# A product-key memory layer: the DMA sums start from copies made by ScalarE, similarities in single-pass pieces, second turn's rows ahead of the loop

### What does this kernel compute?

```python
q = (x @ Wq).reshape(b, n, HEADS, DIM) * DIM ** (-0.5)
sim = jnp.einsum('pbnhd,pkhd->pbnhk', q_pk, pk_keys)        # scores of the two halves, 64 each
scores, idx = jax.lax.top_k(sim, PK_TOPK)                   # 16 of each half
score = scores[0][..., :, None] + scores[1][..., None, :]   # 256 sums
final_scores, pk_idx = jax.lax.top_k(score, FINAL_TOPK)     # 16 of them
final_scores = jax.nn.softmax(final_scores, axis=-1)
k = jnp.einsum('bnhk,bnhkd->bnhd', kv_scores, keys_table[ind])
v = jnp.einsum('bnhk,bnhkd->bnhd', kv_scores, values_table[ind])
sim = jnp.where(causal, jnp.einsum('bihd,bjhd->bhij', q, k), neg)
out = jnp.einsum('bhij,bjhd->bhid', jax.nn.softmax(sim, axis=-1), v)
return out.transpose(0, 2, 1, 3).reshape(b, n, HEADS * DIM) @ Wo
```

### What does the change do?

Five things, all within the memory layer. ScalarE copies the first rows into zdma (fill), and the DMA that GpSimd issues adds the second rows from DRAM; the DMA that brought the second rows is gone. The query and the keys of the attention are split into a high and a low part stacked on the 128 partitions, and each fp32 similarity matmul becomes two fp32r ones. The shifted rows of turn 1 are made before the loop instead of in turn 0. The attention's slots and the projection of values move one slot back, combine of the candidates from x = 14 to x = 15. Some semaphores are merged.

```diff
-    ATT = [dict(sim=11 + 4 * it, peak=12 + 4 * it, exp=14 + 4 * it, turn=15 + 4 * it, copy=16 + 4 * it, out=17 + 4 * it,
-                add=18 + 4 * it) for it in range(TT)]
+    ATT = [dict(sim=12 + 4 * it, peak=13 + 4 * it, exp=15 + 4 * it, turn=16 + 4 * it, copy=17 + 4 * it, out=18 + 4 * it,
+                add=19 + 4 * it) for it in range(TT)]
...
-        ks = sb("ks", [P, 2, S])
-        qs = sb("qs", [P, B, S])
+        ks = sb("ks", [P, 2, S], F32R)
+        qs = sb("qs", [P, B, 2, S], F32R)
...
-            def fetch_spread(n, half):
-
-                sp.wait_ge(s["stored"], 32 * (n + 1))
-                if n:
-                    sp.wait_ge(s["product"], (n - 1) * JT + 2 * last_of[half] + 2)
-                src = twice_d[n % 2].rearrange("(s q) h t -> s q h t", s=4)[:, 2 * half:2 * half + 2].rearrange("s q h t -> s (q h t)")
-                sp.dma_start(zdma[:, 2 * half:2 * half + 2].rearrange("p q h t -> p (q h t)"),
-                             src.unsqueeze(0).broadcast_to([NK // 2, 4, 4 * S])).then_inc(spread_in[half], 16)
...
             def sum_by_dma(n, half):
 
-                pool.wait_ge(first_in[n % 2], 16 * (n // 2 + 1))
-                pool.wait_ge(spread_in[half], 16 * (n + 1))
-                G.dma_start(zdma[:, 2 * half:2 * half + 2].rearrange("p q h t -> p q (h t)"),
-                            first[:, n % 2].rearrange("p h t -> p (h t)").unsqueeze(1).broadcast_to([P, 2, 2 * S]),
-                            accum_op=ALU.add).then_inc(summed[half], 16)
+                pool.wait_ge(s["doubled"], 16 * (n + 1))
+                pool.wait_ge(s["filled"], 4 * n + 2 * half + 2)
+                src = twice_d[n % 2].rearrange("(s q) h t -> s q h t", s=4)[:, 2 * half:2 * half + 2].rearrange("s q h t -> s (q h t)")
+                G.dma_start(zdma[:, 2 * half:2 * half + 2].rearrange("p q h t -> p (q h t)"),
+                            src.unsqueeze(0).broadcast_to([NK // 2, 4, 4 * S]), accum_op=ALU.add).then_inc(summed[half], 16)
 
             combine(0)
             offsets(0)
             combine(1)
+            offsets(1)
             for n in range(N):
                 for x in range(TWINS):
-                    if n + 1 < N:
-                        if x == 3:
-                            offsets(n + 1)
-                    if x == 2:
+                    if x == 3 and 0 < n < N - 1:
+                        offsets(n + 1)
+                    if x == (2 if n else 3):
                         sum_by_dma(n, 0)
                     if x == 9:
                         sum_by_dma(n, 1)
-                    if x == 14 and n + 2 < N:
+                    if x == 15 and n + 2 < N:
                         combine(n + 2)
...
+                query = qs[:, b, hd % 2, it * P:w]
                 if it:
-                    T.matmul(to[:, 0:w - P], qs[:, b, it * P:w], ks[:, hd % 2, 0:w - P], start=True, stop=True)
-                T.matmul(to[:, w - P:w], qs[:, b, it * P:w], ks[:, hd % 2, w - P:w], start=True, stop=False)
+                    T.matmul(to[:, 0:w - P], query, ks[:, 0, 0:w - P], start=True, stop=False)
+                    T.matmul(to[:, 0:w - P], query, ks[:, 1, 0:w - P], start=False, stop=True)
+                T.matmul(to[:, w - P:w], query, ks[:, 0, w - P:w], start=True, stop=False)
+                T.matmul(to[:, w - P:w], query, ks[:, 1, w - P:w], start=False, stop=False)
                 T.matmul(to[:, w - P:w], identb[:], cmask[:], start=False, stop=True).then_inc(s["sim"], 1)
...
-            warm_up(nc, k, 44)
+            warm_up(nc, k, 30)
+            turn_fin(1)
+            warm_up(nc, k, 20)
...
-                        if jp == 11:
+                        if jp == 12:
                             for x in range(TT):
                                 value_project(m, x)
...
-                    if jp == 8 and n + 1 < N:
+                    if jp == 8 and 0 < n < N - 1:
                         turn_fin(n + 1)
...
+            def fill(n, half, i):
+
+                if n and i == 0:
+                    act.wait_ge(s["product"], (n - 1) * JT + 2 * last_of[half] + 2)
+                act.wait_ge(first_in[n % 2], 16 * (n // 2 + 1))
+                A.activation(zdma[:, 2 * half + i], first[:, n % 2], ACT.Copy).then_inc(s["filled"], 1)
+
             def copy_query(n):
 
                 act.wait_ge(s["qready"], n // B // 2 * B + n % B + 1)
-                A.activation(qs[:, n % B, :], X[:], ACT.Copy, scale=D ** -0.5).then_inc(s["qcopy"], 1)
+                for part in range(2):
+                    A.activation(qs[0:D, n % B, part, :], X[part * D:(part + 1) * D, :], ACT.Copy, scale=D ** -0.5).then_inc(s["qcopy"], 1)
+
+            def high_keys(m):
+
+                act.wait_ge(s["kready"], 2 * m + 1)
+                for part in (1, 0):
+                    A.activation(ks[part * D:(part + 1) * D, 0, :], Y[D:P, :], ACT.Copy).then_inc(s["khigh"], 1)
...
             copy_scores(1)
             sums(0)
+            copy_turned(1)
+            sums(1)
+            for i in range(2):
+                fill(0, 0, i)
             exps(0)
...
+                        if jp == LAG + 3:
+                            high_keys(m)
...
+                    if jp in (9, 10):
+                        fill(n, 1, jp - 9)
+                    if jp in (26, 27) and n + 1 < N:
+                        fill(n + 1, 0, jp - 26)
...
-                rows = slice(m // B % 2 * D, (m // B % 2 + 1) * D)
-                V.tensor_tensor(ks[rows, m // B % 2, :], Y[rows, :], kvs[D:P, :], ALU.mult).then_inc(s["kready"], 1)
+                V.tensor_tensor(Y[D:P, :], Y[D:P, :], kvs[D:P, :], ALU.mult).then_inc(s["kready"], 1)
+
+            def low_keys(m):
+
+                e.wait_ge(s["kready"], 2 * m + 1)
+                e.wait_ge(s["khigh"], 2 * m + 2)
+                V.tensor_tensor(ks[0:D, 1, :], Y[D:P, :], ks[D:P, 0, :].bitcast(F32), ALU.subtract).then_inc(s["kready"], 1)
+
+            def low_query(n):
+
+                t = n // B // 2 * B + n % B
+                for part in range(2):
+                    e.wait_ge(s["qcopy"], 2 * t + part + 1)
+                    V.scalar_tensor_tensor(qs[D:P, n % B, part, :], X[part * D:(part + 1) * D, :], D ** -0.5,
+                                           qs[0:D, n % B, part, :].bitcast(F32), ALU.mult, ALU.subtract).then_inc(s["qlow"], 1)
...
+            bounded(1, 0)
             for n in range(N):
...
+                        if jp == LAG + 1 and m // B % 2 == 0:
+                            low_query(m)
                         if jp == LAG + 2:
                             scale_keys(m)
-                        if jp == 12:
+                        if jp == LAG + 4:
+                            low_keys(m)
+                        if jp == 13:
                             scale_values(m)
...
-                        if jp == 6:
+                        if jp == 6 and n:
                             bounded(n + 1, 0)
```

More of the change, by code:

```diff
@@ L837, in memory_turns @@
         s = {x: sem(x) for x in (
-            "xturned", "xhigh", "xlow", "zinv", "zleft", "pool", "scores", "sscopy",
-            "ranked", "cands", "offsets", "zexp", "fin", "abturned", "abcopy", "added_z", "exp", "weight",
-            "product", "kvcopy", "qready", "qcopy", "zrow", "zrcopy", "zbcast", "kready", "vproj", "vready",
+            "xturned", "xhigh", "xlow", "zinv", "zleft", "pool", "scores", "sccopy",
+            "ranked", "cands", "offsets", "zexp", "fin", "abturned", "doubled", "added_z", "exp", "weight",
+            "product", "kvcopy", "qready", "qcopy", "qlow", "zrow", "zrcopy", "khigh", "kready", "vproj", "vready",
             "sim", "peaked", "prob", "probt", "ptcopy", "attout", "added", "dve",
-            "stored", "second_in0", "second_in1", "second_in2", "first_in0", "first_in1", "spread_in0", "spread_in1", "summed0", "summed1")}
+            "stored", "second_in0", "second_in1", "second_in2", "first_in0", "first_in1", "filled", "summed0", "summed1")}
         first_in = (s["first_in0"], s["first_in1"])
         second_in = (s["second_in0"], s["second_in1"], s["second_in2"])
-        spread_in = (s["spread_in0"], s["spread_in1"])
         summed = (s["summed0"], s["summed1"])
@@ L884, in store @@
                 j = n % 2
-                sp.wait_ge(s["abcopy"], n + 1)
+                sp.wait_ge(s["sccopy"], 2 * n + 2)
                 if n >= 2:
@@ L890, in store @@
                     for half in range(2):
-                        sp.wait_ge(spread_in[half], 16 * (n - 1))
+                        sp.wait_ge(summed[half], 16 * (n - 1))
                 sp.dma_start(rows_d[j], abt[:]).then_inc(s["stored"], 16)
-            def store_twice(n):
-                j = n % 2
-                sp.dma_start(twice_d[j], abt[A_ROWS:A_ROWS + DMA_ROWS].unsqueeze(1).broadcast_to([DMA_ROWS, 2, S])).then_inc(s["stored"], 16)
+                sp.dma_start(twice_d[j], abt[A_ROWS:A_ROWS + DMA_ROWS].unsqueeze(1).broadcast_to([DMA_ROWS, 2, S])).then_inc(s["doubled"], 16)
```

(55 more changed lines are left out.)

### Where does the old version spend its time?

One profiled execution on the slowest core, in us unless ns is written; L12 is line 12 of the kernel. 1 busy time (PEld: TensorE's weight loads), 2 busy tenths in 40 slices (PEclk: granted clock), 3 DMA queues, 4 the chain that ended last, 5 costly groups with the idle time before them and its releaser, 6 DMA issues. The chain is left out here.

```text
span 773.1 us, 10388 instructions; the slowest of 8 cores (761.5 to 773.1 us)
## 1 busy us (share of the span) xinstructions
PE 722.1 (93%) x3172; PEld 425.6 (55%) x3172; DVE 576.1 (75%) x1631; ACT 437.6 (57%) x790; POOL 557.4 (72%) x436
## 2 busy tenths in 40 slices
PE   7988939699989999999999999999999999999887
PEld 6936914354545455555555555555555555556564
DVE  7886538487868787978788888888887977673665
ACT  7522136475746666666656565757574766563554
POOL 1530188878978988898989798979988999750610
PEclk7798969899999999999999999999999999999999
DMA  8300296969896898789878987898789686730000
GB/s 229 113 1 1 99 271 154 260 165 271 229 303 157 273 265 281 198 249 299 251 247 199 342 200 261 211 336 221 230 242 307 186 272 165 260 55 1 1 2 14
DMA packets 30489, 151.15 MB, mean 195 GB/s; under 512 B 4981, under 2 KB 5564, under 8 KB 19138
## 3 DMA queue, kind: packets, MB, share of 16 engines
q1 hardware_dynamic: 21730, 116.94, 43.4%
q0 software_dynamic: 8704, 33.56, 23.7%
HBM read 111.42 MB, written 5.51 MB: 151 GB/s over the span
## 5 line engine op out<-in xcount | busy, mean ns | idle before, releaser
L983 POOL TENSOR_TENSOR k_zw<-k_first,k_second 128x1024 f32<-128x1024 f32 x192 | 461.4, 2548 | 3.7 <-DMA k_second<-rows_all 2.1
L1045 PE MATMUL bank<-k_zw,k_table 128*128 128x512 f32 x768 | 374.6, 608 | 17.3 <-ACT k_kvs L1241 13.9
L1397 DVE SCALAR_TENSOR_TENSOR k_zw<-k_zw,bank_twin 128x1024 f32<-128x1024 f32 x192 | 231.8, 1214 | 53.9 <-ACT bank_twin L1229 53.1
L1229 ACT ACTIVATE bank_twin<-k_zw 128x1024 f32<-128x1024 f32 x192 | 196.7, 1025 | 119.9 <-POOL k_zw L983 60.7
L1045 PEld LDWEIGHTS bank<-k_zw,k_table 128*128 128x128 f32 x768 | 137.3, 193 | 140.3 <-issue 122.2
L1045 PE MATMUL bank<-k_zdma,k_table 128*128 128x512 f32 x256 | 126.9, 599 | 0.0
L1397 DVE SCALAR_TENSOR_TENSOR k_zdma<-k_zdma,bank_twin 128x1024 f32<-128x1024 f32 x64 | 77.5, 1211 | 14.5 <-ACT bank_twin L1229 13.9
L1229 ACT ACTIVATE bank_twin<-k_zdma 128x1024 f32<-128x1024 f32 x64 | 65.3, 1020 | 14.0 <-DMA k_zdma<-k_first 7.7
L1045 PEld LDWEIGHTS bank<-k_zdma,k_table 128*128 128x128 f32 x256 | 46.4, 190 | 46.9 <-issue 43.5
L990 POOL DMA_DIRECT2D k_zdma<-k_first x32 | 38.9, 1215 | 31.0 <-DMA k_zdma<-rows_twice 29.7
L1128 PEld LDWEIGHTS bank<-k_vp,k_pt 128*128 128x128 f32 x300 | 42.9, 191 | 28.7 <-issue 28.7
(11 more groups left out here) (315 smaller groups left out, 907.1 us busy)
## 6 DMA issues: line engine op xcount, KB each, us to landing
k_second<-rows_all SPq DMA_DIRECT2D x48, 1024.0 KB, 10.8
k_zdma<-rows_twice SPq DMA_DIRECT2D x32, 1024.0 KB, 6.9
k_zdma<-k_first POOLq DMA_DIRECT2D x32, 1024.0 KB, 9.6
k_table<-in_table SPq DMA_DIRECT2D x8, 2048.0 KB, 15.7
k_first<-rows_all SPq DMA_DIRECT2D x16, 512.0 KB, 8.6
rows_all<-k_abt SPq DMA_DIRECT2D x16, 256.0 KB, 2.0
rows_twice<-k_abt SPq DMA_DIRECT2D x16, 64.0 KB, 9.5
wtab<-in_w_tables SPq DMA_DIRECT2D x1, 288.0 KB, 2.9
```

The lines of the kernel that those rows point to most:

```text
L983: G.tensor_tensor(zw[:, i % RING], first[:, n % 2], second[:, i % len(BY_POOL)].unsqueeze(1).broadcast_to([P, 2, S]), ALU.add).then_inc(s[ ...
L1045: T.matmul(KV[:], table[:, hd % 2, jp, :], sums_of(n, x % TWINS)[:, jp % 2], start=jp == 0, stop=jp == JT - 1).then_inc(s["product"], 1)
L1229: A.activation(k["twin"][x % 2][:], sums_of(n, i), ACT.Exp).then_inc(s["exp"], 1)
L1397: V.scalar_tensor_tensor(sums_of(n, i).rearrange("p h t -> p (h t)"), sums_of(n, i).rearrange("p h t -> p (h t)"), -SHIFT, k["twin"][x % 2 ...
```

### What were the times without the change?

| what | value |
|---|---|
| time, median of 3 executions (lowest, highest) | 778.64 us (773.93, 782.66) |
| the profiled execution's own time | 774.95 us |
| its span on the slowest core | 773.1 us |
| TensorE busy | 722.1 us (93%) |
| VectorE busy | 576.1 us (75%) |
| GpSimd busy | 557.4 us (72%) |
| ScalarE busy | 437.6 us (57%) |
| DMA moved | 151.15 MB, mean 195 GB/s |
| spans of the 8 cores | 761.5 to 773.1 us |
| mean granted TensorE clock of the 8 cores | 0.966 to 0.984 |

### What was predicted before the run?

The prediction took TensorE as the bound in the turns and summed 778.6 - 8 (similarities) - 4 (start) + 8 (new waiting) = 775 us, range 761 to 790.

### What happened to the run time?

Change in run time: +10.0%.

The changed kernel takes 856.15 us (median of 4) against 779.26 us for the kernel before: ratio 1.0996, 95% interval 1.0931 to 1.1061. It is slower by some 77 us, far outside the range that was given.

A forecast was written before the change was run, and what follows sets the result against it.

The forecast's parts named there:

- the GpSimd wait for the fills fits its slack: In the turns: GpSimd's waiting for ScalarE's copies of the first rows was claimed to fit its spare time; no us counted.
- Less DMA traffic gives nothing, since TensorE waits for none: Whole kernel: moving less data by DMA was claimed to save nothing, because TensorE waits for no DMA.
- The early rows: At the start: making the second turn's rows ahead removes TensorE's 9.5 us wait, with ScalarE's added work counted 4 us less.
- The similarities: In each turn: split 384- and 256-column similarities save 0.5 us, narrow ones stay; 8 us less over 15 turns.
- The new waits: Before each turn's first softmax: ScalarE's four 1.02 us fills and key copies add 0.5 us a turn, 8 us in all.
- The strongest way to the other side: In 15 turns: ScalarE's fills and key copies come late, 1.5 us more each, 797 us; slower by over 1% had 0.22.

### Why was the prediction wrong?

It said 775 us and no change as likely as a gain; measured were 856.15 us against 779.26 us.

**The main cause: ScalarE's fills stand too late in its list.** The new sums make a loop that did not exist: ScalarE copies the first rows, GpSimd may issue the adding DMA only then, and ScalarE's own exponential of twin 12 needs what that DMA brings. Twin 12 is one of the four that the DMA adds. In the changed kernel GpSimd waits 124.8 us in all for the copies, ScalarE 77.6 us for the DMA, and TensorE 60.2 us for softmaxes, 56.7 us of it for the one that stands behind that exponential. With the new sums alone put into the kernel before, it took 854.45 us (one run); with the same instructions and only two of the copies moved from slots 9 and 10 to slot 6 of ScalarE's list, 767.5 us. Those 87 us are the price of the place.

**The step that failed** is the sentence "the GpSimd wait for the fills fits its slack", which put that wait at nothing. GpSimd's own slack was not the point: its wait was passed on to the DMA, and from there to ScalarE and TensorE, and a turn took 42.6 us instead of 37.1 where 0.5 us of new waiting had been counted. The prediction weighed the fills as 1.02 us pieces of ScalarE's time, and that price was right (1.05 us each), but it never followed what waits for them. It also put all four before a turn's first softmax; only the two in slots 9 and 10 stand there, the others in slots 26 and 27.

**The DMA got slower because it was late.** In one turn that was followed through the trace, two fetches and a table load had been issued in the 2.5 us before it, and ScalarE could go on 16.9 us after its issue. In the six turns with such a table load this took 15.3 to 17.6 us, in eight without 12.2 to 15.1 us. With the next turn's fetches held back until it had landed, the median landing went from 10.8 to 8.8 us, and the kernel took 819.94 us with these copies in the same late slots. The Trainium skill, "DMA: Bandwidth & Descriptors", section "Issuing engines are not separate DMA queues", says that DMAs run on the same 16 engines and interleave, whichever engine started them; the runs agree, by the 8.8 us of GpSimd's DMA once SyncE's fetches were held back.

**The clock added to it.** In one turn of the changed kernel TensorE stood 6.5 us for a softmax; the granted clock was 1.00 in the 10 us before that stretch and 0.76 in the 10 us after it; between 300 and 600 us its mean was 0.94, in the kernel before 1.00. The Trainium skill, "TensorE: Matmul & The Clock Gate", section "HAM oscillation — how this bites in real kernels", describes such a loop, where each wait for a DMA lets the clock fall to half; the turn that was followed agrees, with its 0.76, though here it is ScalarE that waits for the DMA and TensorE stands behind it. The prediction had no term for the clock. What it cost by itself was not separated from the waits.

**"Less DMA traffic gives nothing, since TensorE waits for none":** right for the turns. With the copies sooner and nothing else of the change, a turn took 37.1 us as before, though DMA moved 117.6 MB instead of 151.2. But in the first turn GpSimd had waited 3.4 us for the DMA that is gone, and the sums with sooner copies bring the first turn's products to their copy at 141.9 us instead of 149.6. What the rest of that gain comes from was not followed.

**The early rows, counted at 4 us less,** gave nothing in the time: alone they took 777.08 us against 777.21 us. The wait of 9.5 us was gone, but TensorE then stood 2.8 us ahead of the loop and 5.2 and 1.8 us for products of the first turn. In the one execution that was profiled, the first turn's products came to their copy 4.6 us sooner in the median of the eight cores, and the 15 turns behind took 4 us more; why is open. The changed kernel's start at 142.1 us does not need them: the sums with sooner copies reach 141.9 us without.

**The similarities, counted at 0.5 us a turn less,** gave 0.33 us by the length of their pieces. With the old sums put back, the second pieces of 384 and 256 columns took 337 and 282 ns, 150 and 98 ns less than before, close to the 154 and 102 worked out; the first pieces took 422 and 364 ns, only 65 and 16 less. The row that the size was taken from, of 396 ns, is itself the second of a pair whose first took 796 ns. The narrow pieces stayed nearly as said, at 276 to 306 ns where they had been 274 and 275. **The new waits, counted at 8 us in all, were mis-sized** even without the new sums. That kernel took 791.42 us, 1.7% more than before. A turn took 37.9 us instead of 37.1 on the slowest core, 37.3 instead of 36.8 in the median of the eight, so some 0.9 to 1.2 us of loss a turn ate the 0.33 us and more. The tail took 5 us more, which the prediction did not count at all: at the last turn nothing covers the way of the keys through ScalarE and VectorE, TensorE stands 0.7 us as before and then 1.8 us for the keys, and the clock is at 0.63 and 0.68 in the 20 us around and behind that, 1.00 in the kernel before. How the loss of a turn splits into waits, the slots moved back by one and the lower clock (0.97 in the mean between 300 and 600 us) was not separated.

**The strongest way to the other side,** copies late for similarities and softmax alike, 797 us, named the right engine and the right list. It missed that the lateness runs through a DMA of 8 to 17 us before it comes back, and its 1.5 us a turn were 5.5.

**What is left.** With the sooner copies in the full change 800.24 us were measured, 9 us above the same kernel with the old sums. TensorE then waits 12.3 us for the row copy that stands behind the fills in ScalarE's list, 6.0 us with the old sums. Whether another order frees both was not tried. The fastest kernel measured has the new sums with sooner copies and nothing else of the change: 767.5 us against 777.21 us.

### What carries over to other kernels?

When work moves to an engine with spare time, ask who waits for it and when its place in that engine's order comes up; a copy of 1 us that is done 6 us late can hold a DMA of 10 us, and the engine that made it late may be the one that needs the result. Put what releases a transfer at the first place where its inputs allow it, ahead of work that nobody waits for yet, and ahead of other transfers that would otherwise be queued first. A wait taken away from an engine can come back as other waits of the same engine: the 9.5 us of the first turn were worth nothing in the time.

### What did the runs show of the hardware?

The same 1 MB adding DMA landed in 7.8 to 17.0 us in one kernel (300 to 600 us). The long ones had fetches issued just before them, and the longest a 2 MB table load as well; with the copies sooner or the fetches held back the longest landing was 13.3 us. Added to SBUF from DRAM (median 8.4 us with the copies sooner) it was no slower than added from SBUF in the kernel before (9.4 us).

With the split keys TensorE stood 0.7 and then 1.8 us at the last turn, and the mean granted clock was 0.63 and 0.68 in the two stretches of 10 us from there; in the kernel before, with 0.7 us alone, it was 1.00.
